# Attention maxima of the third head quad: eight ticks of six items, or seven ticks of up to seven

## The chip, the cores and the metric

The kernel runs on one core of one Trainium2 chip. The metric is the device time of one execution in microseconds (us); lower is better.

## What is computed

Four sequences of 1024 tokens with 256 features go through a state-space layer, a feed-forward layer with binarized weights, an attention layer and a mixture of 15 experts, each with a residual and a layer norm behind it. The change touches the attention layer alone:

```python
q = proj(Wq) * scale ; k = proj(Wk) ; v = proj(Wv)      # 16 heads of 16
causal = j <= i ; local = causal & (j >= i - 64)
w = softmax(where(mask, q @ k.T, -1e30)) ; out = w @ v   # heads 0-7 causal, heads 8-15 local
```

## The kernel before

The attention phase handles four heads at a time, a *quad*. A sequence has four quads; their order is global, local, global, local (by `ORDER` and `GLOBAL`), so there are 16 quads Q = 4b + p for sequence b = 0 to 3. For each quad, TensorE (PE) first projects queries and keys and splits them into three bf16 parts, which go out to a scratch tensor in memory and come back as stacks of six row groups (`a_qs`, `a_ks`; twelve transfers of 128 KB, six issued by SyncE in `fill_stacks`, six by GpSimd in `fill_keys`). The stacks live in a ring of three.

Softmax takes two passes over the scores. In the first, `scores1` on PE computes the scores of one *item* (a stretch of up to 512 keys for 128 queries, or two local stretches) into one of two PSUM banks, and VectorE (DVE) takes the row maximum of it in `maxima`. Item n may enter its bank only when DVE is through with item n-2 (`max_done`). A global quad has 48 items: per head 128, 256, 384, 512 keys, then 512+128, 512+256, 512+384 and 512+512. When all are done, `maxima_end` signals, PE turns the maxima over (`turn_maxima`, L1629), and they go into three further rows of the stack. In the second pass `scores2` computes scores minus maxima, ScalarE (ACT) takes the exponential, and `values` multiplies with v.

All of it is written out by hand as *ticks*, 26 in a sequence: 9 for the first quad, 4 for the second, 9, 4. In tick l every engine goes through its part in program order. PE: for each of four heads, `scores2` of the next tick's step, then a share of the tick's first-pass items (of six items 1, 2, 1 and 2; of seven 1, 2, 2 and 2), with `turn_maxima` behind the second head; then projections, if the tick has any; then `values`. DVE: two items, then `remainder`, `add_residual` or `invert` as the tables say, then the other items, then `raise_keys`, `maxima_rest` and `maxima_end`.

Tables by tick say what else stands in one. `MAX_AT` gives the first-pass items: ticks 2 to 9 those of the third quad of the same sequence (Q = 4b + 2), 11 to 14 of the fourth, 15 to 22 of the next sequence's first, 24 to 27 (the last two are ticks 0 and 1 of the next sequence) of its second. `FILL_AT` has the stack of the third quad filled in tick 25 of the sequence before; its first item waits for all twelve transfers:

```python
if item == 0:
    pe.wait_ge(stacked[Q % RING], (Q // RING + 1) * STACK_LOADS)
    pe.wait_ge(stacked_keys[Q % RING], (Q // RING + 1) * STACK_LOADS)
```

`TURN_AT` turns the second quad's maxima in tick 2. `QK_AT` projects in ticks 3, 4, 7, 8, 15, 16, 20 and 21, and `OUT_AT` the output in 6, 9, 10 and 11 (not in the first sequence). In the first sequence DVE also sets rows of a stack to one (`raise_keys`, L2097) at the end of tick 1, ahead of `maxima_end`.

Of the kernel before, what the change touches and what calls it, by code (L numbers as in the profile page):

```python
# [1354 lines left out]
def attn_phase(nc, XN, XT, P, ident, wqk, wv, wo, bo, masks, R, router_w, router_b, pads, slots):  # L1355
# [30 lines left out]
    def queries(j, chunk):  # L1386

        first = max(j * 128, chunk * CH)
        return first, (chunk + 1) * CH - first

    def max_base(Q):
        return (Q // 4) * sum(MAX_COUNT) + sum(MAX_COUNT[:Q % 4])

    MAX_AT = {}
    for first, offset, each, ticks in ((2, 2, 6, 8), (11, 3, 4, 4), (15, 4, 6, 8), (24, 5, 4, 4)):
        for k in range(ticks):
            MAX_AT[first + k] = (offset, each * k, each)

    def maxima_at(b, l):

        if l in (0, 1):
            offset, first, each = MAX_AT[26 + l]
            Q = 4 * (b - 1) + offset
        elif l in MAX_AT:
            offset, first, each = MAX_AT[l]
            Q = 4 * b + offset
        else:
            return 0, []
        return Q, list(range(first, first + each)) if 0 <= Q < NQ else []
# [64 lines left out]
    with ctx:  # L1474
# [143 lines left out]
        def _(pe):  # L1618
# [56 lines left out]
            def scores1(Q, items):  # L1675

                for item in items:
                    at = max_base(Q) + item
                    bank = MAXIMA + at % 2
                    q, k = qs[Q % RING], ks[Q % RING]  # L1680
# [3 lines that stand above are left out]
                    if at >= 2:  # L1684

                        pe.wait_ge(max_done, at - 1)
                    if GLOBAL[Q % 4]:
                        h, n = divmod(item, len(MAX_GLOBAL))
                        t, first, keys = MAX_GLOBAL[n]
                        last = nc.tensor.matmul(P[:, bank, 0:keys], q[0:ROWS, h, t * 128:(t + 1) * 128],  # L1690
                                                k[0:ROWS, h, first:first + keys], start=True, stop=True)
                    else:
                        h, n = divmod(item, QT // 2)
                        for t in (2 * n, 2 * n + 1):
                            col = (t % 2) * 192
                            cut = WIN if t == 0 else 0
                            last = nc.tensor.matmul(P[:, bank, col + cut:col + 192], q[0:ROWS, h, t * 128:(t + 1) * 128],
                                                    k[0:ROWS, h, t * 128 - WIN + cut:(t + 1) * 128],
                                                    start=True, stop=True)
                    last.then_inc(s1_ready, 1)  # L1700
# [71 lines left out]
            def logits(l):  # L1772
                if l == 18:
                    pe.wait_ge(max_done, max_base(NQ - 1) + MAX_COUNT[3])
                pe.wait_ge(side_free, SIDE_JOB["flip", (NB - 2, {18: (0, 1), 20: (1, 1)}[l])] + 1)
                first = LOGITS_AT[l]
                last = logits_pe(nc, R, P[:, MAXIMA, (first - 16) * 16:(first - 12) * 16], XT, range(first, first + 4))
                if l == 20:
                    last.then_inc(R.logits_ready, 1)
# [220 lines left out]
        def _(dve):  # L2000
# [28 lines left out]
            def maxima(Q, items):  # L2029
                for item in items:  # L2030
                    at = max_base(Q) + item
                    bank = MAXIMA + at % 2
                    dve.wait_ge(s1_ready, at + 1)
                    if GLOBAL[Q % 4]:
                        h, n = divmod(item, len(MAX_GLOBAL))
                        t, first, keys = MAX_GLOBAL[n]
                        dst = mx[Q % 2][:, h, t:t + 1] if t < 4 else mx2[Q % 2][:, h, t - 4, first // CH:first // CH + 1]
                        if first + keys == (t + 1) * 128:
                            nc.vector.tensor_tensor_reduce(P[:, bank, 0:keys], P[:, bank, 0:keys], causal[:, CH - keys:CH],  # L2039
                                                           1.0, LOWEST, ALU.add, ALU.max, dst).then_inc(max_done, 1)  # L2040
                        else:
                            nc.vector.tensor_reduce(dst, P[:, bank, 0:keys], axis=AX.X, op=ALU.max).then_inc(max_done, 1)  # L2042
                    else:
                        h, n = divmod(item, QT // 2)
                        for t in (2 * n, 2 * n + 1):
                            cut = WIN if t == 0 else 0
                            at_col = (t % 2) * 192 + cut
                            scores = P[:, bank, at_col:at_col + 192 - cut]
                            last = nc.vector.tensor_tensor_reduce(scores, scores, mask[:, 1, cut:192], 1.0, LOWEST,
                                                                  ALU.add, ALU.max, mx[Q % 2][:, h, t:t + 1])  # L2050
                        last.then_inc(max_done, 1)
# [486 lines left out]
def block_kernel(nc, T, out):  # L2538


    bc_scratch = nc.dram_tensor("bc_scratch", [2 * NS, CH], FP32, kind="Internal").ap()
    slots = [nc.dram_tensor(f"e_xs{part}", [PART_TILES[part] * SLOT, D], FP32, kind="Internal").ap()
             for part in range(PARTS)]
    ctx = ExitStack()
    with ctx:
        XN = ctx.enter_context(nc.sbuf_tensor("XN", [128, TOK // 128, D], FP32))
        ident = ctx.enter_context(nc.sbuf_tensor("ident", [128, 128], FP32))
        P = ctx.enter_context(nc.psum_tensor("P", [128, 8, CH], FP32))
        ident_loaded = ctx.enter_context(nc.semaphore("ident_loaded"))
        with nc.Block() as block:  # L2550
            @block.sync
            def _(sync):
                sync.dma_start(ident[:, :], T["eye"]).then_inc(ident_loaded, 16)
                sync.wait_ge(ident_loaded, 16)
        mamba_phase(nc, XN, P, ident, T["x_tok"], T["x_feat"], T["m_w_in"], T["m_conv_w"], T["m_conv_b"],
                    T["m_w_x"], T["m_w_dt"], T["m_b_dt"], T["m_a_log"], T["m_w_out"], bc_scratch,
                slots)
        XT = ctx.enter_context(nc.sbuf_tensor("XT", [128, 2, TOK], FP32))
        ffn_phase(nc, XN, XT, P, ident, T["f_w1"], T["f_b1"], T["f_w2"], T["f_b2"])
        R = Routing(lambda name, shape, dt=FP32: ctx.enter_context(nc.sbuf_tensor(name, shape, dt)),  # L2560
                    lambda name: ctx.enter_context(nc.semaphore(name)))
        attn_phase(nc, XN, XT, P, ident, T["a_wqk"], T["a_wv"], T["a_wo"], T["a_bo"], T["a_masks"],
                   R, T["e_rw"], T["e_rb"], T["e_pads"], slots)
        moe_phase(nc, XN, XT, P, ident, T["e_w"], T["e_b1"], T["e_b2"], R, slots, out)
# [75 lines left out]
```

## Time and profile before

| | |
|---|---|
| time, median of 3 runs | 2434.64 us (2424.91, 2434.64, 2435.93) |
| profiled execution, its own time | 2429.45 us |
| its span, first to last instruction | 2427.4 us |
| mean granted PE clock | 0.925 |
| attention phase in it | about 1260 to 1950 us |
| PE busy over the span | 1989.8 us (82%) |

The profile is of one execution. Rows of the timeline give a start, a duration and what was idle ahead of it; a chain of equal instructions is merged into one row (x2, x16), and matmuls overlap, so a row's duration can exceed the distance to the next start.

### The profile page before, as it was taken

The numbers are of one execution on the slowest core, as the hardware profiler recorded it, in microseconds if no ns is written. First come the engines' busy times: TensorE is split into PE (matmuls) and PEld (weight loads), VectorE is DVE, ScalarE is ACT, GpSimd is POOL, SyncE is SP. The second block draws the span as 40 slices with busy tenths as digits, with TensorE's granted clock in tenths as the row PEclk, the third lists the DMA queues.
The fourth block names the chain that finished last, engine by engine and source line by source line (L and its number), as shares of the span: only waits on it lengthen the run. The fifth ranks groups of instructions, "written<-read, shape, count | busy, mean of one in ns | idle before, by whom it ended". The sixth has DMA issues, their size and how long they took to land. (4 is left out here: it accounts for less than half of the span.)

```text
span 2427.4 us, 29674 instructions
## 1 busy us (share of the span) xinstructions
PE 1989.8 (82%) x8682; PEld 1127.8 (46%) x8700; DVE 1581.5 (65%) x3332; ACT 1177.4 (49%) x1864; POOL 1329.2 (55%) x1222
## 2 busy tenths in 40 slices
PE   6888878797979696659965788888878959999993
PEld 2333333333334343137852243543545546888882
DVE  1889988898989898963654755555554533222485
ACT  4574838484747565437741454464453511333330
POOL 1888888897979797946731222222231157300475
PEclk9899999899989899989987899999998979999997
DMA  4322130404040504020013344424342026444573
GB/s 178 123 96 94 60 131 36 154 36 155 14 176 1 188 2 180 0 72 18 18 33 69 65 87 76 80 50 76 63 85 45 12 86 244 151 138 135 182 239 121
DMA packets 91612, 228.78 MB, mean 94 GB/s; under 512 B 20209, under 2 KB 37249, under 8 KB 82881
## 3 DMA queue, kind: packets, MB, share of 16 engines
q1 hardware_dynamic: 73216, 188.71, 23.9%
q0 software_dynamic: 13824, 37.77, 6.9%
q8 instruction: 62, 1.02, 0.2%
q10 hardware_dynamic: 4416, 0.53, 0.2%
q14 instruction: 94, 0.76, 0.1%
HBM read 152.11 MB, written 69.99 MB: 91 GB/s over the span
## 5 line engine op out<-in xcount | busy, mean ns | idle before, releaser
L925 POOL TENSOR_TENSOR m_dbu<-m_u,m_bc 128x512 f32<-128x512 f32 x512 | 637.2, 1274 | 4.5 <-POOL m_u L919 3.4
L704 PE MATMUL P<-m_g,ident 128*128 128x512 f32 x1024 | 517.2, 638 | 142.2 <-DVE m_g L1003 140.2
L831 ACT ACTIVATE P<-m_z,a_neg 128x512 f32<-128x512 f32 x512 | 336.3, 683 | 342.5 <-DVE m_g L1003 189.1
L704 PEld LDWEIGHTS P<-m_g,ident 128*128 128x128 f32 x1024 | 189.0, 197 | 445.1 <-DVE m_g L1003 255.5
L1828 ACT ACTIVATE a_pT<-P 128x512 f32<-128x512 f32 (+1 forms) x416 | 217.2, 562 | 222.5 <-PE P L1728 80.3
L1003 DVE TENSOR_TENSOR m_g<-P,m_bc 128x512 f32<-128x512 f32 x384 | 257.6, 671 | 13.1 <-PE P L704 13.1
L994 DVE TENSOR_TENSOR_SCAN P<-P,m_dbu 128x512 f32<-128x512 f32 x192 | 228.7, 1218 | 43.2 <-ACT P L831 27.3
L994 DVE TENSOR_TENSOR_SCAN P<-P,m_state,m_dbu 128x512 f32<-128x512 f32 x192 | 239.3, 1277 | 20.6 <-POOL m_dbu L925 12.7
L905 POOL TENSOR_TENSOR m_g<-m_h,m_bc 128x512 f32<-128x512 f32 x128 | 164.3, 1284 | 112.8 <-PE P L704 59.8
L2431 POOL DMA_INDIRECT e_late<-e_ys,r_index x96 | 97.1, 1011 | 214.5 <-DMA e_ys<-e_y 186.3
L1690 PE MATMUL P<-a_ks,a_qs 96*128 96x512 bf16 (+3 forms) x384 | 133.6, 356 | 89.5 <-DVE a_mx L2042 29.4
L2039 DVE CUSTOM_DVE_ANT_0 P<-P,a_causal 128x128 f32<-128x128 f32 (+3 forms) x256 | 124.8, 497 | 99.4 <-PE P L1690 97.9
L2345 PE MATMUL P<-e_wts,e_hT 128*128 (+1 forms) x736 | 179.1, 383 | 1.4 <-DVE XN L2470 1.4
L1955 POOL TENSOR_TENSOR a_parts<-a_rest,a_parts 128x512 bf16<-128x512 f32 x32 | 36.9, 1155 | 252.8 <-ACT a_parts L1851 252.8
L2042 DVE TENSOR_REDUCE a_mx<-P 128x1 f32<-128x512 f32 x128 | 88.3, 690 | 98.1 <-PE P L1690 95.8
L2345 PEld LDWEIGHTS P<-e_wts,e_hT 128*128 128x128 f32 x736 | 138.9, 191 | 25.8 <-issue 5.6
L2478 DVE COPY e_y<-P 128x512 f32<-128x512 f32 x76 | 52.4, 690 | 148.5 <-PE P L2345 148.4
L2328 PE MATMUL P<-e_xT,e_w_up 128*128 128x256 f32 x608 | 143.8, 379 | 0.0
L194 POOL DMA_INDIRECT e_xs<-XN,r_index x96 | 93.6, 975 | 61.6 <-issue 28.2
L1718 PE MATMUL P<-a_qs,a_ks 99*128 99x512 bf16 (+3 forms) x384 | 119.4, 344 | 9.5 <-DMA a_qs<-a_mparts 4.8
L1690 PEld LDWEIGHTS P<-a_ks,a_qs 96*128 96x128 bf16 x384 | 38.1, 100 | 176.0 <-DVE a_mx L2039 80.5
L2328 PEld LDWEIGHTS P<-e_xT,e_w_up 128*128 128x128 f32 x608 | 109.7, 190 | 11.8
(314 smaller groups left out, 3619.6 us busy)
## 6 DMA issues: line engine op xcount, KB each, us to landing
m_bc<-bc_scratch SPq DMA_DIRECT2D x64, 1024.0 KB, 6.7
e_xin<-e_xs SPq DMA_DIRECT2D x76, 256.0 KB, 2.9
e_ys<-e_y SPq DMA_DIRECT2D x76, 256.0 KB, 2.1
e_xs<-m_blank SPq DMA_DIRECT2D x8, 1600.0 KB, 13.8
a_scratch<-a_parts SPq DMA_DIRECT2D x16, 768.0 KB, 3.4
a_qs<-a_scratch SPq DMA_DIRECT2D x96, 128.0 KB, 5.0
a_ks<-a_scratch POOLq DMA_DIRECT2D x96, 128.0 KB, 5.0
e_wts<-in_e_w SPq DMA_DIRECT2D x16, 512.0 KB, 3.7
```

The lines of the kernel that those rows point to most:

```text
L704: nc.tensor.matmul(P[:, Y[dt % 2], :], ident[:, :], g[:, r, :], start=(q == 0 and r == 0), stop=(q == 3 and r == 3)).then_inc(summed, 1)
L831: nc.scalar.activation(P[:, r, :], delta[half][:, dt, :], ACT.Exp, scale=a_neg[:, dt, q * 4 + r:q * 4 + r + 1]).then_inc(dA_ready, 1)
L905: nc.gpsimd.tensor_tensor(g[:, 3, :], h3[:, :], bc[:, NS + q * 4 + 3, :], ALU.mult).then_inc(g_pool, 1)
L925: nc.gpsimd.tensor_tensor(dbu[:, r, :], du[half][:, dt, :], bc[:, q * 4 + r, :], ALU.mult).then_inc(dbu_ready, 1)
L994: nc.vector.tensor_tensor_scan(out, P[:, r, :], dbu[:, r, :], initial, ALU.mult, ALU.add).then_inc(h_ready, 1)
L1003: nc.vector.tensor_tensor(g[:, r, :], P[:, r, :], bc[:, NS + q * 4 + r, :], ALU.mult).then_inc(g_dve, 1)
L1690: last = nc.tensor.matmul(P[:, bank, 0:keys], q[0:ROWS, h, t * 128:(t + 1) * 128], k[0:ROWS, h, first:first + keys], start=True, stop=True)
L1718: last = nc.tensor.matmul(P[:, bank, col:col + count], k[0:ROWS + 3, h, j * 128:(j + 1) * 128], q[0:ROWS + 3, h, first:first + count], sta ...
L1828: nc.scalar.activation(pT[T % 2][:, h, 0:count], P[:, unit % 3, 0:count], ACT.Exp).then_inc(p_ready, 1)
L2039: nc.vector.tensor_tensor_reduce(P[:, bank, 0:keys], P[:, bank, 0:keys], causal[:, CH - keys:CH], 1.0, LOWEST, ALU.add, ALU.max, dst).then ...
L2328: last = nc.tensor.matmul(P[:, 2 + i % 2, m * width:(m + 1) * width], lhsT, rhs, start=(k == 0), stop=(k == 1))
L2345: last = nc.tensor.matmul(sums, hT[i % 2][:, k, a * 128:(a + 1) * 128], rhs, start=(k == 0), stop=(kind == "routed" and k == 1))
```

## The change

The third quad's items no longer begin in tick 2. They take ticks 3 to 8 by sevens and tick 9 with six, in the same order; tick 9 ends with the same item as before, in the same tick.

```diff
+    SEVENS = [(3, 0, 7), (4, 7, 7), (5, 14, 7), (6, 21, 7), (7, 28, 7), (8, 35, 7), (9, 42, 6)]
+
 ...
     for first, offset, each, ticks in ((2, 2, 6, 8), (11, 3, 4, 4), (15, 4, 6, 8), (24, 5, 4, 4)):
         for k in range(ticks):
             MAX_AT[first + k] = (offset, each * k, each)
+
+    for tick, at, count in SEVENS:
+        MAX_AT[tick] = (2, at, count)
+    del MAX_AT[2]
```

The instructions themselves are the same; their places change. Line numbers of the changed kernel are 6 higher behind the table. On PE, tick 2 of the second sequence before: L1718 is `scores2`, L1690 a first-pass item, L1629 the turned maxima, L1757 `values`.

```order
L1718 MATMUL P<-a_qs,a_ks 128x512
L1690 MATMUL P<-a_ks,a_qs 128x128
L1718 MATMUL P<-a_qs,a_ks 128x512
L1690 MATMUL P<-a_ks,a_qs 128x256
L1690 MATMUL P<-a_ks,a_qs 128x384
L1629 MATMUL P<-ident,a_mx 128x128
L1718 MATMUL P<-a_qs,a_ks 128x512
L1690 MATMUL P<-a_ks,a_qs 128x512
L1718 MATMUL P<-a_qs,a_ks 128x512
L1690 MATMUL P<-a_ks,a_qs 128x512
L1690 MATMUL P<-a_ks,a_qs 128x128
L1757 MATMUL P<-a_pT,a_vpad 17x256 x8
```

The first item stands behind one `scores2`, and all the rest of the tick behind it. Now, from the same place of PE on (L1724 is `scores2`, L1635 the turned maxima, L1763 `values`, L1696 an item):

```order
L1724 MATMUL P<-a_qs,a_ks 128x512 x2
L1635 MATMUL P<-ident,a_mx 128x128
L1724 MATMUL P<-a_qs,a_ks 128x512 x2
L1763 MATMUL P<-a_pT,a_vpad 17x256 x8
L1724 MATMUL P<-a_qs,a_ks 128x512
L1696 MATMUL P<-a_ks,a_qs 128x128
L1724 MATMUL P<-a_qs,a_ks 128x512
L1696 MATMUL P<-a_ks,a_qs 128x256
L1696 MATMUL P<-a_ks,a_qs 128x384
L1724 MATMUL P<-a_qs,a_ks 128x512
L1696 MATMUL P<-a_ks,a_qs 128x512 x2
L1724 MATMUL P<-a_qs,a_ks 128x512
```

The whole of tick 2 and the first `scores2` of tick 3 now stand ahead of the first item. On DVE, in the same tick 2 before (L2039 an item with a mask and the read of its result, L2042 one without, L2071 `invert`, L2063 and L2066 `maxima_rest`):

```order
L2039 ISA P,a_mx<-P,a_causal 128x256
L2039 ISA a_mx 128x1
L2071 RECIPROCAL a_den_pack<-a_den_pack 128x32
L2039 ISA P,a_mx<-P,a_causal 128x384
L2039 ISA a_mx 128x1
L2039 ISA P,a_mx<-P,a_causal 128x512
L2039 ISA a_mx 128x1
L2042 TENSOR_REDUCE a_mx<-P 128x1
L2039 ISA P,a_mx<-P,a_causal 128x128
L2039 ISA a_mx 128x1
L2063 SCALAR_TENSOR_TENSOR a_mrest<-P,a_mparts 32x128
L2066 MEMSET a_spare 128x1
```

`invert` and `maxima_rest` stand between and behind the items. On DVE at the same place now (L2065 `maxima_end` of the second quad, L2077 `invert`, L2069 and L2072 `maxima_rest`, L2045 and L2048 items):

```order
L2065 MEMSET a_spare 128x1
L2077 RECIPROCAL a_den_pack<-a_den_pack 128x32
L2069 SCALAR_TENSOR_TENSOR a_mrest<-P,a_mparts 32x128
L2072 MEMSET a_spare 128x1
L2045 ISA P,a_mx<-P,a_causal 128x128
L2045 ISA a_mx 128x1
L2045 ISA P,a_mx<-P,a_causal 128x256
L2045 ISA a_mx 128x1
L2045 ISA P,a_mx<-P,a_causal 128x384
L2045 ISA a_mx 128x1
```

Both now come ahead of every item of the third quad. On PE in tick 4 before, six items stand ahead of the projection L1637:

```order
L1718 MATMUL P<-a_qs,a_ks 128x512
L1690 MATMUL P<-a_ks,a_qs 128x128
L1718 MATMUL P<-a_qs,a_ks 128x512
L1690 MATMUL P<-a_ks,a_qs 128x256
L1690 MATMUL P<-a_ks,a_qs 128x384
L1718 MATMUL P<-a_qs,a_ks 128x512
L1690 MATMUL P<-a_ks,a_qs 128x512
L1718 MATMUL P<-a_qs,a_ks 128x512
L1690 MATMUL P<-a_ks,a_qs 128x512
L1690 MATMUL P<-a_ks,a_qs 128x128
L1637 MATMUL P<-XT,a_wqk_sb 128x512 x2
```

And now seven, other ones of the same quad, ahead of the projection L1643:

```order
L1724 MATMUL P<-a_qs,a_ks 128x512
L1696 MATMUL P<-a_ks,a_qs 128x256
L1724 MATMUL P<-a_qs,a_ks 128x512
L1696 MATMUL P<-a_ks,a_qs 128x512
L1696 MATMUL P<-a_ks,a_qs 128x384
L1724 MATMUL P<-a_qs,a_ks 128x512
L1696 MATMUL P<-a_ks,a_qs 128x512 x2
L1724 MATMUL P<-a_qs,a_ks 128x512
L1696 MATMUL P<-a_ks,a_qs 128x128
L1696 MATMUL P<-a_ks,a_qs 128x256
L1643 MATMUL P<-XT,a_wqk_sb 128x512 x2
```

The third head has two items where it had one, and the projection stands behind one item more.

## Rows read from the trace of the kernel before

**Rows 1.** The page: busy time, share of the span and instructions of each engine.

```profile
PE 1989.8 (82%) x8682; PEld 1127.8 (46%) x8700; DVE 1581.5 (65%) x3332; ACT 1177.4 (49%) x1864; POOL 1329.2 (55%) x1222
```

**Rows 2.** Groups, attention phase: line, engine, count | busy us, mean ns | idle before, releasers.

```profile
L1690 PE MATMUL P<-a_ks,a_qs 96*128 96x512 bf16 (+3 forms) x384 | 133.6, 356 | 89.5 <-DVE a_mx L2042 29.4 <-DMA a_qs<-a_scratch 20.0 <-DVE a_mx L2039 19.5
L2039 DVE CUSTOM_DVE_ANT_0 P<-P,a_causal 128x128 f32<-128x128 f32 (+3 forms) x256 | 124.8, 497 | 99.4 <-PE P L1690 97.9
...
L2042 DVE TENSOR_REDUCE a_mx<-P 128x1 f32<-128x512 f32 x128 | 88.3, 690 | 98.1 <-PE P L1690 95.8
```

**Rows 3.** PE's timeline, second sequence, ticks 2 to 4: start, us, instruction, idle.

```profile
1496.82 0.39 PE L1718 MATMUL P<-a_qs,a_ks 99*128 99x512 bf16 x1
1504.39 0.29 PE L1690 MATMUL P<-a_ks,a_qs 96*128 96x128 bf16 x1 [7.18 <-DMA a_qs<-a_scratch]
...
1516.17 0.39 PE L1718 MATMUL P<-a_qs,a_ks 99*128 99x512 bf16 x1
```

**Rows 4.** PE's timeline, third sequence, from the first item to tick 4.

```profile
1659.36 0.27 PE L1690 MATMUL P<-a_ks,a_qs 96*128 96x128 bf16 x1 [6.01 <-DMA a_qs<-a_scratch]
...
1662.72 1.91 PE L1757 MATMUL P<-a_pT,a_vpad 128*17 128x256 f32 x16
1664.56 0.39 PE L1718 MATMUL P<-a_qs,a_ks 99*128 99x512 bf16 x1
...
1667.89 1.88 PE L1637 MATMUL P<-XT,a_wqk_sb 128*128 128x512 f32 x4
...
1670.68 0.39 PE L1718 MATMUL P<-a_qs,a_ks 99*128 99x512 bf16 x1
```

**Rows 5.** PE's timeline, fourth sequence, the first item and tick 4.

```profile
1816.45 0.29 PE L1690 MATMUL P<-a_ks,a_qs 96*128 96x128 bf16 x1 [6.83 <-DMA a_qs<-a_scratch]
...
1827.76 0.39 PE L1718 MATMUL P<-a_qs,a_ks 99*128 99x512 bf16 x1
```

**Rows 6.** DMA issues from 1488 to 1505 us: count, KB each, median us to landing.

```profile
a_qs<-a_scratch SPq DMA_DIRECT2D x6, 128.0 KB, 9.4
a_ks<-a_scratch POOLq DMA_DIRECT2D x6, 128.0 KB, 9.5
```

**Rows 7.** PE's timeline, fourth sequence, tick 15, which holds no items.

```profile
1908.15 0.60 PE L1718 MATMUL P<-a_qs,a_ks 99*128 99x512 bf16 x2
...
1910.54 0.82 PE L1718 MATMUL P<-a_qs,a_ks 99*128 99x512 bf16 x3
```

**Rows 8.** Windows: length, busy time by engine, granted PE clock, DMA share, GB/s.

```profile
1508.00:1512.00 4.00, 3.73 (x23) 1.05 (x16) 1.97 (x9) 1.37 (x3) 0.42 (x1) 0.64 0.04 8
...
1659.40:1664.50 5.10, 5.10 (x26) 1.54 (x26) 3.48 (x14) 1.94 (x4) 0.00 (x0) 0.50 0.02 3
1664.60:1670.60 6.00, 5.22 (x26) 1.54 (x22) 3.62 (x9) 3.04 (x6) 0.42 (x1) 1.00 0.15 37
```

**Rows 9.** DVE's timeline, first sequence, the end of tick 1.

```profile
1360.16 3.47 DVE L2097 MEMSET a_ks<- 3x4096 bf16 x1 [0.91 <-issue]
```

**Rows 10.** PE's timeline, first sequence, tick 2.

```profile
1362.99 0.22 PE L1690 MATMUL P<-a_ks,a_qs 96*128 96x128 bf16 x1 [3.29 <-issue]
...
1364.36 0.42 PE L1629 MATMUL P<-ident,a_mx 128*128 128x128 f32 x1
1364.58 0.63 PE L1718 MATMUL P<-a_qs,a_ks 99*128 99x512 bf16 x1
...
1366.71 1.45 PE L1757 MATMUL P<-a_pT,a_vpad 128*17 128x256 f32 x16
1368.09 0.39 PE L1718 MATMUL P<-a_qs,a_ks 99*128 99x512 bf16 x1
```

**Rows 11.** PE's timeline, first sequence, the end of tick 5.

```profile
1383.54 0.92 PE L1690 MATMUL P<-a_ks,a_qs 96*128 96x512 bf16 x2 [0.74 <-DVE a_mx L2042]
1384.38 1.74 PE L1757 MATMUL P<-a_pT,a_vpad 128*17 128x512 f32 x8
```

**Rows 12.** PE's timeline, second sequence, the end of tick 5.

```profile
1526.35 1.05 PE L1757 MATMUL P<-a_pT,a_vpad 128*17 128x512 f32 x8
```

## The prediction

> **What bounds the kernel now.** I read the page first: PE is busy 82% of the span, more than any other engine [rows 1], and since every engine works through the attention phase in one fixed order, a place where PE stands idle there is paid in full. The page's chain of work does not reach back into this phase, so I went on to the groups of instructions by line. The first-pass items (L1690) had 89.5 us of PE idle time ahead of them in the 384 matmuls. Two things ended it: DVE's maxima (29.4 and 19.5 us), because an item must wait for the one two before it, and the transfers that fill the stack (20.0 us) [rows 2].
>
> PE's timeline shows where those 20.0 us lie: in tick 2 of the second, third and fourth sequence, ahead of the third quad's first item, 7.18, 6.01 and 6.83 us [rows 3, 4, 5]. The twelve transfers of 128 KB take a median of 9.4 to 9.5 us each to land [rows 6]. In the first sequence the same place waits 3.29 us [rows 10].
>
> The windows show a second cost of that wait. After it PE runs at a granted clock of 0.50, the 1.2 GHz level, until 1664.5 in the third sequence, 5.1 us after the first item, and then at 1.00 [rows 8]. In the second sequence the window 1508 to 1512 has a mean of 0.64: 72% of it at the lower level, so up to about 1510.9, 6.5 us after the item.
>
> **What the change removes.** The fill is issued before tick 2, by events of ticks 23 to 25 that stay as they are, so I take the landing as fixed and count from it. Call it L: 1504.39, 1659.36 and 1816.45. Before, only one `scores2` of tick 2 stood ahead of the wait; the rest of tick 2 and all of tick 3 followed L, and tick 4 began 11.78, 11.32 and 11.31 us after L [rows 3, 4, 5].
>
> Now all of tick 2 stands ahead of the wait. A tick of the same step without items is to be seen in the fourth sequence's tick 15, turned maxima included: 1910.54 − 1908.15 = 2.39 us [rows 7]. So it fits into the old wait. L came 7.57 us after tick 2's start in the second sequence [rows 3], and by the waits 6.4 and 7.2 us in the others; with tick 3's first `scores2`, PE would still stand idle for some 5.0, 3.8 and 4.6 us. The wait gets shorter but does not go.
>
> After L there is left, now: tick 3 with seven items, without its first `scores2`. I build it from the third sequence. From the first item to `values`, six items with three `scores2` and the turned maxima took 1662.72 − 1659.36 = 3.36 us at the lower clock. A seventh item adds DVE's time for one: (124.8 + 88.3)/384 = 0.555 us [rows 2]; the turned maxima, 0.22 us in the first sequence [rows 10], are gone. That is 3.7 us. Projection and `values` of tick 3 take 1670.68 − 1667.89 = 2.79 us at the full clock. If the clock rises as long after L as before, 5.15 us, then 1.45 us of these run at half, doing 0.73, and 2.06 us are left: tick 4 begins 7.2 us after L. In the second sequence, with 6.5 us, 2.8 us at half do 1.4 and 1.4 are left: 7.9 us. The gain up to tick 4 is 11.78 − 7.9, 11.32 − 7.2 and 11.31 − 7.2: 3.9, 4.1 and 4.1, together **12.1 us**.
>
> **What it adds.** Ticks 4 to 8 get one item more each. While a tick's items run, PE waits for DVE: in the first sequence's tick 5 the last pair of items waited 0.74 us [rows 11]. So I price an item at DVE's 0.555 us, not at PE's own 0.22 us for a matmul of 512 columns (three take 0.82, two 0.60 [rows 7]). Five of them in three sequences: 15 × 0.555 = **8.3 us** given back. Bounds: if PE's own pace counted, 15 × 0.22 = 3.3 us; if each brought three times the items' mean idle time for DVE besides, (29.4 + 19.5)/384 = 0.13 us, because wide items now meet in other ticks, 15 × 0.95 = 14 us. I take the middle, since the 0.555 are measured over the same items.
>
> **The first sequence.** There the next thing is late. DVE's memset of the key rows runs until 1360.16 + 3.47 = 1363.63 [rows 9], and `maxima_end`, for which the turned maxima wait, stands behind it. PE would get through two `scores2` of tick 2 and wait for that instead of the fill: to about 1363.8. Before, the rest of tick 2 from the turned maxima on took 1368.09 − 1364.36 = 3.73 us [rows 10], with three items in it. Without them: the turned maxima 0.22, two `scores2` at 0.44 (the lower clock, twice 0.22) and `values` 1.38, or 2.5 us; tick 3 begins at 1366.3 instead of 1368.09, a gain of 1.8. Six added items cost 3.3. The first sequence loses **1.5 us** (between a gain of 0.5 by PE's pace and a loss of 4).
>
> **What moves at no cost.** `invert` and `maxima_rest` come ahead of the items on DVE, in a stretch where DVE has nothing else. `invert` waits for a small transfer; behind it on DVE stands `maxima_rest`, and on ACT the sending of the inverses. If that transfer is slow among the fill's, all of them wait, but so does PE, for L. Three transfers of maxima rows and the inverses now go out while the fill is still landing. They are a few rows against 1.5 MB [rows 6], and I price the delay of L at nothing, with 0.5 us in each of the three sequences as the bound.
>
> **The sum.** −12.1 + 8.3 + 1.5 = **−2.3 us**: 2429.45 for the profiled execution becomes 2427.2. The median of the runs shown is 5.2 us above that execution, so on it the forecast is 2434.64 − 2.3 = **2432.3 us**. The three runs lie 11 us apart, about 0.45%, so half a percent (12 us) is about what a measurement can tell from no change, and I expect less than that.
>
> **Rivals.**
> *The clock does not fall, or rises sooner*, since the wait is shorter. Then tick 3 after L takes its full-clock time, 1670.68 − 1664.56 = 6.12, plus 0.56, less its first `scores2` 0.23: 6.45, against 7.2 to 7.9. That is 0.75 to 1.45 a sequence, some 3 us in all: 2429. For it: after the shorter wait of the first sequence `values` took 1.38 us, against 1.84 in the third. Against: 3.8 to 5 us of idle time are left, more than those 3.29.
>
> *The added items cost nothing*, because ticks with a projection or output have slack I do not see. At PE's pace the 8.3 are 3.3 and the 1.5 a small gain: −9 us, 2425. Against it stands the idle time ahead of the items [rows 2].
>
> *Denser ticks let the clock fall more often*, the one that ends slower. In the first sequence's tick 5 there was no DMA wait, only waits for DVE, and `values` took 1.74 us there against 1.05 in the second sequence [rows 11, 12]: 0.7 us for one such fall, with the tick after it perhaps 1.5. Seven items lengthen these stretches by a sixth. At 1 to 1.5 us, two or three falls in all bring the sum to zero; two more in each sequence are eight, 8 to 12 us: 2438 to 2442. Against: the same tick of the second sequence, with the same waits, did not fall [rows 12]. A page of the Trainium skill has such a rule: short idle stretches between groups of matmuls that cycle through PSUM banks make the clock go up and down, at a cost in throughput ("TensorE: Matmul & The Clock Gate", section "A second HAM failure mode: psum-queue depth-cycling"). By that rule the sum would be that of this rival; rows 11 agree, rows 12 do not.
>
> *The wait only moves*: L itself comes later by the small transfers, or an item costs 0.95. The 12.1 become 10.6, the 8.3 become 14, the 1.5 become 4: +7 us, 2442 at worst, 2437 at the middle.
>
> **Chances.** Forecast (between 4 us gained and 1 lost) 0.45, clock stays up 0.17, items free 0.1, more falls 0.13, wait moves 0.15. The bounds reach from about 9 us faster to 7 or 8 slower; with the spread of the runs around a median the range is 2422 to 2443. Faster by over 0.5% needs free items and a clock that stays up together, and a lucky median: 0.08. Slower by over 0.5% needs falls in every sequence: 0.07. That leaves 0.85.
>
> **What the profile would show.** Right: in tick 2 of the last three sequences 2.4 us without items; the wait for the fill at 3.8 to 5 us ahead of tick 3's first item, the landing as long after tick 2's start as now (7.6, 6.4, 7.2 us); tick 4 starting 7 to 8 us after the landing; ticks 4 to 8 each about half a microsecond longer; in the first sequence a wait for the turned maxima up to the memset's end. Wrong: ticks 4 to 8 at their old length, or longer by 1 us and more with a granted clock of 0.5 in them; a landing that comes later; new waits in tick 10, where the third quad's maxima are turned.

## The result: slower by 0.65%, and the profile after

The changed kernel took 2447.03 us (median of 6 runs, 2444.62 to 2449.22) against 2430.22 us for the kernel before (6 runs, 2424.91 to 2435.93): a ratio of 1.0065, 95% interval 1.0047 to 1.0082. Run again, the same kernel came to 1.0044 (below). Its profiled execution took 2446.22 us, its span 2444.3 us, 16.9 us more than before.

The trace shows differences ahead of the change too. I compare by where PE's first `scores2` of a tick starts (in a tick of a local quad, its first L1728, or L1734 after the change). Tick 2 of the first sequence, the first place at which anything stands differently, starts at 1368.14 us instead of 1359.31: 8.8 us later already. From there to tick 11 of the last sequence, behind the last moved item, it is 540.0 us instead of 530.5. So the changed ticks cost **9.5 us** in this trace; 8.8 us lie ahead of them, and 1.4 come back behind. The two ends, before and after:

```profile
1359.31 0.39 PE L1718 MATMUL P<-a_qs,a_ks 99*128 99x512 bf16 x1
...
1889.81 0.25 PE L1728 MATMUL P<-a_qs,a_ks 99*128 99x192 bf16 x1
```

```profile
1368.14 0.60 PE L1724 MATMUL P<-a_qs,a_ks 99*128 99x512 bf16 x2
...
1908.09 0.25 PE L1734 MATMUL P<-a_qs,a_ks 99*128 99x192 bf16 x1
```

PE's timeline of the changed kernel, second sequence: tick 2, tick 3 with the wait, the start of ticks 4 and 5 (columns as in [rows 3]).

```profile
1509.47 0.61 PE L1724 MATMUL P<-a_qs,a_ks 99*128 99x512 bf16 x2
...
1511.86 0.39 PE L1724 MATMUL P<-a_qs,a_ks 99*128 99x512 bf16 x1
1517.04 0.29 PE L1696 MATMUL P<-a_ks,a_qs 96*128 96x128 bf16 x1 [4.80 <-DMA a_qs<-a_scratch]
...
1525.06 0.39 PE L1724 MATMUL P<-a_qs,a_ks 99*128 99x512 bf16 x1
...
1528.11 0.39 PE L1696 MATMUL P<-a_ks,a_qs 96*128 96x512 bf16 x1 [0.93 <-DVE a_mx L2045]
...
1529.35 0.28 PE L1696 MATMUL P<-a_ks,a_qs 96*128 96x256 bf16 x1 [0.47 <-DVE a_mx L2045]
1529.47 1.88 PE L1643 MATMUL P<-XT,a_wqk_sb 128*128 128x512 f32 x4
...
1532.27 0.39 PE L1724 MATMUL P<-a_qs,a_ks 99*128 99x512 bf16 x1
```

Tick 2 takes 2.39 us, as forecast; the wait is 4.80 us instead of 7.18 [rows 3]; the landing is 7.57 us after tick 2's start, as before; tick 4 begins 8.02 us after it, where I had 7.9. In this sequence that half of the forecast held. Then the groups of the attention phase:

```profile
L1696 PE MATMUL P<-a_ks,a_qs 96*128 96x512 bf16 (+3 forms) x384 | 134.9, 361 | 86.7 <-DVE a_mx L2048 32.6 <-DVE a_mx L2045 24.5 <-DMA a_ks<-a_scratch 10.5
L2045 DVE CUSTOM_DVE_ANT_0 P<-P,a_causal 128x128 f32<-128x128 f32 (+3 forms) x256 | 124.6, 500 | 103.8 <-PE P L1696 101.4
...
L2048 DVE TENSOR_REDUCE a_mx<-P 128x1 f32<-128x512 f32 x128 | 88.3, 690 | 85.0 <-PE P L1696 82.9
```

DVE's work is the same [rows 2]; PE's idle time ahead of the items hardly fell (89.5 to 86.7 us), because 8.2 us more of it is now waiting for DVE (32.6 + 24.5 against 29.4 + 19.5).

Where that turns into time, third sequence, PE in tick 4:

```profile
1682.26 0.39 PE L1724 MATMUL P<-a_qs,a_ks 99*128 99x512 bf16 x1
...
1685.31 0.39 PE L1696 MATMUL P<-a_ks,a_qs 96*128 96x512 bf16 x1 [0.93 <-DVE a_mx L2045]
...
1686.55 0.28 PE L1696 MATMUL P<-a_ks,a_qs 96*128 96x256 bf16 x1 [0.47 <-DVE a_mx L2045]
1686.67 3.07 PE L1643 MATMUL P<-XT,a_wqk_sb 128*128 128x512 f32 x4
...
1691.11 0.39 PE L1724 MATMUL P<-a_qs,a_ks 99*128 99x512 bf16 x1
```

The tick took 8.85 us. Before it took 6.20: in the second sequence from 1516.17 [rows 3] to 1522.37 (below). PE waits for DVE ahead of two items, and then the projection takes 3.07 us, where the second sequence's tick 4 has 1.88: the clock is down. The windows of tick 3 behind the landing and of tick 4 in the second sequence, and of tick 4 in the third (columns as in [rows 8]):

```profile
1517.00:1525.00 8.00, 7.67 (x22) 2.16 (x22) 4.22 (x15) 3.02 (x6) 0.42 (x1) 0.60 0.17 40
1525.10:1532.20 7.10, 5.47 (x27) 1.51 (x23) 4.39 (x14) 3.47 (x6) 2.27 (x2) 1.00 0.00 0
...
1682.30:1691.00 8.70, 7.07 (x27) 1.71 (x23) 4.39 (x14) 3.47 (x6) 3.46 (x2) 0.80 0.00 1
```

The same tick 4, the same work, the same two waits of 0.93 and 0.47 us, and no transfer to wait for: 7.2 us at a granted clock of 1.00, 8.8 us at a mean of 0.80. So the two waits alone do not decide whether the clock falls; what does is not shown. The fall lies behind the stretch with the two waits, in which PE was busy for 0.90 of 2.30 us; this is the second of these windows of the third sequence's tick 4:

```profile
1682.30:1684.30 2.00, 1.77 (x11) 0.48 (x7) 1.50 (x4) 1.44 (x3) 0.00 (x0) 1.00 0.00 0
1684.30:1686.60 2.30, 0.90 (x5) 0.26 (x5) 2.26 (x8) 0.89 (x3) 0.00 (x0) 1.00 0.01 4
1686.60:1688.40 1.80, 1.80 (x4) 0.81 (x5) 0.63 (x4) 0.46 (x1) 1.27 (x2) 0.67 0.00 0
1688.40:1691.00 2.60, 2.60 (x10) 0.15 (x8) 0.00 (x0) 0.69 (x1) 2.19 (x1) 0.57 0.00 0
```

Before, tick 4 stood at 1.00 in both sequences; the first fence has the end of the second sequence's tick 4, the next the windows:

```profile
1522.37 0.39 PE L1718 MATMUL P<-a_qs,a_ks 99*128 99x512 bf16 x1
```

```profile
1516.20:1522.30 6.10, 5.06 (x26) 1.39 (x22) 3.50 (x13) 3.37 (x6) 2.94 (x2) 1.00 0.03 11
1670.70:1676.80 6.10, 5.06 (x26) 1.41 (x22) 3.51 (x13) 3.37 (x6) 2.93 (x2) 1.00 0.03 12
```

What the tick costs at the full clock can be read from DVE. An item waits for the one two before it, so PE's last item of tick 4 starts when DVE is through with the fourth item before, and with the fifth now. DVE in the third sequence's tick 4, before:

```profile
1673.12 0.73 DVE L2039 CUSTOM_DVE_ANT_0 P<-P,a_causal 128x512 f32<-128x512 f32 x1
1673.77 0.14 DVE L2039 DVE_READ_ACCUMULATOR2_ANT a_mx<- 128x1 f32 x1
```

And now:

```profile
1685.73 0.70 DVE L2045 CUSTOM_DVE_ANT_0 P<-P,a_causal 128x512 f32<-128x512 f32 x1
1686.35 0.14 DVE L2045 DVE_READ_ACCUMULATOR2_ANT a_mx<- 128x1 f32 x1
```

From the tick's start that is 1673.91 − 1670.68 = 3.23 us [rows 4] before, and 1686.49 − 1682.26 = 4.23 now: 1.00 us more, and the tick at the full clock is 1.01 us longer (7.21 against 6.20).

In the first sequence the turned maxima wait for `maxima_end` behind DVE's memset, 3.99 us:

```profile
1368.14 0.60 PE L1724 MATMUL P<-a_qs,a_ks 99*128 99x512 bf16 x2
1372.73 0.30 PE L1635 MATMUL P<-ident,a_mx 128*128 128x128 f32 x1 [3.99 <-DVE a_spare L2065]
...
1375.38 0.61 PE L1724 MATMUL P<-a_qs,a_ks 99*128 99x512 bf16 x1
```

### The profile page after: what moved, and what is told of

Its sections match the earlier page's. It is cut to its first block and busy times, and to the rows that moved or that the text cites. A ratio compares the mean times of both kernels' runs of the same rounds, so it can differ in the third digit from the quotient of the medians.

```text
span 2444.3 us, 29674 instructions
## 1 busy us (share of the span) xinstructions
PE 2007.1 (82%) x8682; PEld 1134.3 (46%) x8700; DVE 1584.0 (65%) x3332; ACT 1178.4 (48%) x1864; POOL 1328.9 (54%) x1222
## 5 line engine op out<-in xcount | busy, mean ns | idle before, releaser
L1696 PE MATMUL P<-a_ks,a_qs 96*128 96x512 bf16 (+3 forms) x384 | 134.9, 361 | 86.7 <-DVE a_mx L2048 32.6
L2045 DVE CUSTOM_DVE_ANT_0 P<-P,a_causal 128x128 f32<-128x128 f32 (+3 forms) x256 | 124.6, 500 | 103.8 <-PE P L1696 101.4
L2048 DVE TENSOR_REDUCE a_mx<-P 128x1 f32<-128x512 f32 x128 | 88.3, 690 | 85.0 <-PE P L1696 82.9
L1724 PE MATMUL P<-a_qs,a_ks 99*128 99x512 bf16 (+3 forms) x384 | 119.5, 347 | 9.8 <-DMA a_qs<-a_mparts 4.9
L1696 PEld LDWEIGHTS P<-a_ks,a_qs 96*128 96x128 bf16 x384 | 38.2, 100 | 172.9 <-DVE a_mx L2045 82.2
```

## The experiments

The theory after the result (A): the late start gains about what was forecast, but a seventh item costs a tick more than DVE's mean item, and in the denser ticks the clock falls. The rival (B): the loss is an accident of the run, or comes from what lies ahead. The table gives the ratio to the kernel before on the same chip with its 95% interval, and from each run's own profile the start of tick 2 of the first sequence (ahead of the change) and the distance D from there to tick 11 of the last; all in us.

| run | ratio | start | D |
|---|---|---|---|
| before | | 1359.3 | 530.5 |
| after | 1.0065 (1.0047 to 1.0082) | 1368.1 | 540.0 |
| again | 1.0044 (1.0023 to 1.0064) | 1363.9 | 540.5 |
| null | 0.9992 (0.9979 to 1.0006) | 1362.0 | 530.4 |
| early | 1.0080 (1.0053 to 1.0106) | 1368.8 | 551.5 |
| twelve | 1.0039 (1.0022 to 1.0056) | 1367.6 | 530.6 |
| fillers | 1.0040 (1.0019 to 1.0061) | 1370.2 | 537.3 |
| free_before | one run, 2406.82 | 1363.6 | 505.1 |
| free_after | one run, 2422.37 | 1362.1 | 520.4 |
| held | 0.9919 (0.9897 to 0.9941) | 1366.3 | 502.7 |
| held_after | 0.9926 (0.9908 to 0.9944) | 1364.2 | 505.3 |
| held_three | 0.9908 (0.9888 to 0.9929) | 1368.9 | 509.2 |

**again**: the changed kernel, no edit.

> The changed kernel once more, unaltered. Its first profile is 16.9 us longer than that of the kernel before, but only about 9 us of that arise in the ticks whose items moved; 8.8 us are there already at tick 2 of the first sequence, ahead of any moved item. Theory A (density): the moved items cost 9 us every time, and what lies ahead of them is chance: the distance from tick 2 of the first sequence to the end of the last sequence's tick 10 is again 9 us longer than before, and the start of that tick 2 comes anywhere between 0 and 9 us later. Theory B (an accident of the run): the attention part too falls back to within 3 us of before, and the ratio to 1.002 or less.

D is 540.5, 10.0 us above before; the start came 4.6 us later. Theory A holds for the attention ticks, and B falls. Tick 4 was 8.8 us long in all four sequences here.

**null**: the change's table, with the old numbers.

```diff
-    SEVENS = [(3, 0, 7), (4, 7, 7), (5, 14, 7), (6, 21, 7), (7, 28, 7), (8, 35, 7), (9, 42, 6)]
+    SEVENS = [(2, 0, 6), (3, 6, 6), (4, 12, 6), (5, 18, 6), (6, 24, 6), (7, 30, 6), (8, 36, 6), (9, 42, 6)]
 ...
-    del MAX_AT[2]
```

> The kernel before, with the table written as the change writes it but with sixes from tick 2, so that every item stands where it stood. Theory A (the change costs about 10 us in the attention ticks, and what lies ahead of them differs by chance): the same time as before, ratio 0.998 to 1.002, and the distance from tick 2 of the first sequence to tick 11 of the last one 530 us, as before, whatever comes ahead of it. If instead the later start of that tick 2 in all profiles of edited kernels (1363.9 to 1370.2 us against 1359.3) belongs to any edit, it starts at 1364 or later here too and the kernel is 5 to 9 us slower.

No difference, and D is 530.4. The start at 1362.03 and tick 11's at 1892.48 are in PE's timeline:

```profile
1362.03 0.39 PE L1723 MATMUL P<-a_qs,a_ks 99*128 99x512 bf16 x1
...
1892.48 0.25 PE L1733 MATMUL P<-a_qs,a_ks 99*128 99x192 bf16 x1
```

So D repeats within 0.1 us where nothing moves, and the start differs by some us from profile to profile. That 0.1 is partly luck: ticks 2 to 10 of the third sequence took 67.7 us here against 65.6 before, with a fall of the clock in ticks 5 and 6, and other ticks made it up. So 2 us more or less in one sequence of a single trace show nothing.

**early**: the density without the late start.

```diff
-    SEVENS = [(3, 0, 7), (4, 7, 7), (5, 14, 7), (6, 21, 7), (7, 28, 7), (8, 35, 7), (9, 42, 6)]
+    SEVENS = [(2, 0, 7), (3, 7, 7), (4, 14, 7), (5, 21, 7), (6, 28, 7), (7, 35, 7), (8, 42, 6)]
 ...
-    del MAX_AT[2]
+    del MAX_AT[9]
```

> Density alone: sevens in ticks 2 to 7, six in tick 8, none in tick 9. The third quad's first item still stands in tick 2, so the wait for the fill stays as before (7.2, 6.0, 6.8 us). Theory A (a seventh item costs 0.74 us in a tick, as between the two traces, and the denser stretches let the clock fall at some 1.6 us a sequence): tick 2 +0.6, ticks 3 to 7 +3.7, falls +1.6, tick 9 without items -2.9: +3.0 a sequence, 12 us slower than before. At 0.555 an item and no falls: +0.5 a sequence, 2 us slower. If density cost only PE's pace of 0.22 an item: 6 us faster than before.

D is 21.0 us longer, more than the 12 expected. The direction is theory A's, the size is not: ticks 2 and 3 of the first sequence alone took 20.6 us instead of 14.9, with the clock down over most of them (means of 0.65 and 0.51), and tick 4 of the other three 9.1 instead of 6.2. The wait stayed (second sequence, PE):

```profile
1524.57 0.29 PE L1696 MATMUL P<-a_ks,a_qs 96*128 96x128 bf16 x1 [6.64 <-DMA a_qs<-a_scratch]
```

**twelve**: the late start with old density, the six items put into tick 9.

```diff
-    SEVENS = [(3, 0, 7), (4, 7, 7), (5, 14, 7), (6, 21, 7), (7, 28, 7), (8, 35, 7), (9, 42, 6)]
+    SEVENS = [(3, 0, 6), (4, 6, 6), (5, 12, 6), (6, 18, 6), (7, 24, 6), (8, 30, 6), (9, 36, 12)]
```

> The late start alone, as far as it goes: ticks 3 to 8 have six items as before, and tick 9 has twelve. Theory A: the gain from tick 2 stays (about 4.3 us in each of the last three sequences, 1.8 in the first), and the six items cost 0.6 to 0.74 each in one tick, 3.6 to 4.4: the sum within 2 us of before, if the clock stays up in tick 9; with a fall there, up to 1.9 us more a sequence, 8 us slower. A theory in which the later start itself does the harm (the small transfers, the order on DVE) has it as slow as the changed kernel, 9 us and more.

D is 530.6, as theory A has it: in this trace the late start as such does no harm. Ticks 4 to 8 of the first three sequences were 28.7 to 32.7 us, at the full clock throughout; tick 9 of the second took 11.73 us instead of 8.76, 0.5 us an item, and of the third, with a fall of the clock, 13.91. Yet the timed runs are 0.39% slower than before, 9 to 10 us, and its profiled execution is its third fastest of ten, with a late start besides. The mean granted clock of the ten is 0.916, that of the kernel before beside them 0.921, so more time at the lower level belongs to it. Whether it fell in tick 9 or ahead of the change can't be seen, since the other nine left no trace; this stays open, and with it whether a late start of the old density is free.

**fillers**: matmuls of zeros where PE waits for DVE.

```diff
+            def filler(count):
+                for _ in range(count):
+                    nc.tensor.matmul(P[:, ACC, :], zeros[:, 0:128], zeros[:, :], start=False, stop=False)
 ...
+    FILLERS = {(l, h): 1 for l in range(4, 9) for h in (1, 2, 3)}
 ...
                     if step_at(T + 1):
                         scores2(T + 1, h)
+                    if 0 <= b < NB:
+                        filler(FILLERS.get((l, h), 0))
```

> The changed kernel with matmuls of zeros added into the running sums (512 columns, one behind each of three heads' scores in ticks 4 to 8, 15 a sequence), which change no value. They stand where PE waits for DVE 0.8 to 1.8 us a tick. Theory A with clock falls as part of the price: the granted clock stays at 1.00 in ticks 4 to 8, and some 5 to 7 us of the loss come back against the changed kernel. If the loss is DVE's pace alone: nothing comes back, or up to 0.2 us a filler is added, 0 to 13 us slower than the changed kernel.

Inconclusive. Ticks 4 to 8 took 34.4, 38.2, 38.2 and 47.3 us against 33.9, 37.6, 37.7 and 49.8 in the changed kernel: ticks at the full clock got up to 0.2 us longer, and the clock still fell once in ticks 4 to 8 of each of the first three sequences, in the third in other ticks (5 and 6) than in the changed kernel's trace. Three more matmuls a tick were not enough to hold it, so the run does not show that PE's idle time is what lets it fall.

**free_before** and **free_after**: the wait taken away from both kernels. The second half of the stack's columns is left out in the last three sequences.

```diff
+                    some = slice(0, CH if Q % 4 == 2 and Q > RING else SEQ)
-                    sync.dma_start(qs[Q % RING][rows, :, :], src).then_inc(stacked[Q % RING], 16)
+                    sync.dma_start(qs[Q % RING][rows, :, some], src[:, :, some]).then_inc(stacked[Q % RING], 16)
 ...
+                    some = slice(0, CH if Q % 4 == 2 and Q > RING else SEQ)
-                    nc.gpsimd.dma_start(ks[Q % RING][rows, :, :], src).then_inc(stacked_keys[Q % RING], 16)
+                    nc.gpsimd.dma_start(ks[Q % RING][rows, :, some], src[:, :, some]).then_inc(stacked_keys[Q % RING], 16)
```

> The kernel before, but the fills of the third quad's stack in the second, third and fourth sequence move half of their columns (the other half keeps old scores' rows), so that they land early. Theory A: the wait in tick 2 goes to zero, tick 2 takes 5 to 5.6 us instead of 11.6 to 12.8, and the clock stays up: 7 us gained in each of three sequences.

> The same in the changed kernel. Theory A: with no wait to fill there is nothing to gain from the later start, and the density shows alone: against the other kernel with early fills tick 2 is 2.6 to 3.2 us shorter, tick 3 0.6 longer, ticks 4 to 8 3.7 longer, falls of the clock 0 to 1.6: 1 to 3 us longer in each of the last three sequences. A theory in which the loss comes from the small transfers or from L has both kernels equal here.

This pair, one execution each, separates the two halves of the change. Without the wait the kernel before gains 25 us in D, and the changed one is 15.2 us behind it. In the last three sequences ticks 2 and 3 took 10.0 to 11.3 us in free_before and 8.6 in free_after; ticks 4 to 8 took 34.0, 32.3 and 42.1 against 37.6, 38.6 and 49.1. PE in the second sequence of free_after, tick 2 to 5:

```profile
1501.31 0.61 PE L1725 MATMUL P<-a_qs,a_ks 99*128 99x512 bf16 x2
...
1503.70 0.39 PE L1725 MATMUL P<-a_qs,a_ks 99*128 99x512 bf16 x1
...
1509.88 0.39 PE L1725 MATMUL P<-a_qs,a_ks 99*128 99x512 bf16 x1
...
1514.35 3.41 PE L1644 MATMUL P<-XT,a_wqk_sb 128*128 128x512 f32 x4
...
1518.67 0.39 PE L1725 MATMUL P<-a_qs,a_ks 99*128 99x512 bf16 x1
```

No wait for a transfer is left, and tick 4 still takes 8.79 us, the projection 3.41 at the lower clock. It did so in all four sequences of free_after (8.84, 8.80, 8.54, 8.55) and in one of free_before (7.89, the others 6.20), so the fall is not new with the seventh item, only more frequent. That one, PE in free_before's second sequence:

```profile
1511.17 0.39 PE L1719 MATMUL P<-a_qs,a_ks 99*128 99x512 bf16 x1
...
1514.51 3.63 PE L1638 MATMUL P<-XT,a_wqk_sb 128*128 128x512 f32 x4
...
1519.06 0.39 PE L1719 MATMUL P<-a_qs,a_ks 99*128 99x512 bf16 x1
```

The expected 1 to 3 us a sequence were too little for the third (3.6) and the fourth sequence (7.5), whose ticks 7 and 8 hold the router's logits.

**held**: the kernel before, with the last two items of a tick put behind work for which PE does not need DVE: one behind the projections, one behind `values`. It holds for all ticks of six items that turn no maxima, those of the first quad (16 to 22) too, but not for ticks 8 and 9 of the last sequence.

```diff
+    def split_at(b, l, items):
+        late = len(items) > 5 and not 4 * b + TURN_AT.get(l, -NQ * 2) in range(NQ) and (b, l) not in ((NB - 1, 8), (NB - 1, 9))
+        return (items[:-2], items[-2:]) if late else (items, [])
 ...
-                    scores1(Q1, items[h * len(items) // 4:(h + 1) * len(items) // 4])
+                    scores1(Q1, now[h * len(now) // 4:(h + 1) * len(now) // 4])
 ...
+                scores1(Q1, held[:1])
                 if logits_at(b, l) is not None:
 ...
                 if step_at(T):
                     values(T)
+                scores1(Q1, held[1:])
```

> The kernel before with the last two items of a tick of six put later on PE: one behind the tick's projections, one behind values (not in ticks that turn maxima, nor in ticks 8 and 9 of the last sequence). If what an item costs is PE's wait for DVE's pace, then PE no longer waits there: ticks 3 to 9 and 16 to 22 get about 1 us shorter each, 40 to 50 us in all, and the clock falls less. If ticks are bound by PE's own work, 0 to 10 us.

It is 0.8% faster than before, and D is 27.8 us shorter, between the two figures; 15.8 of them lie in ticks 2 to 10, the other 12 in ticks 15 to 23. PE in tick 4 of the second sequence:

```profile
1512.64 0.38 PE L1722 MATMUL P<-a_qs,a_ks 99*128 99x512 bf16 x1
...
1514.53 0.39 PE L1694 MATMUL P<-a_ks,a_qs 96*128 96x512 bf16 x1
1515.25 1.98 PE L1641 MATMUL P<-XT,a_wqk_sb 128*128 128x512 f32 x4 [0.34 <-DVE a_spare L2034]
1517.08 0.38 PE L1694 MATMUL P<-a_ks,a_qs 96*128 96x512 bf16 x1
1517.39 1.05 PE L1761 MATMUL P<-a_pT,a_vpad 128*17 128x512 f32 x8
1518.37 0.23 PE L1694 MATMUL P<-a_ks,a_qs 96*128 96x128 bf16 x1
1518.44 0.38 PE L1722 MATMUL P<-a_qs,a_ks 99*128 99x512 bf16 x1
```

Both late items start without a wait for DVE, and the tick is 5.80 us instead of 6.20; others gained up to 0.9. Tick 10 pays some back (8.23 instead of 6.90), since the last item now ends at the tick's edge and the turned maxima wait for it. The clock did not fall in ticks 4 to 8 of the first three sequences, although tick 5 of the second keeps a wait for DVE of 0.96 us. Those five ticks of the second sequence (columns as in [rows 8]), here and in held_after:

```profile
1512.64:1542.16 29.52, 26.85 (x157) 12.06 (x156) 19.37 (x59) 14.20 (x26) 7.60 (x8) 1.00 0.28 64
```

```profile
1510.00:1542.80 32.80, 28.33 (x162) 12.39 (x161) 22.07 (x66) 14.48 (x26) 8.01 (x9) 1.00 0.26 57
```

**held_after** and **held_three**: the changed table with two, and with three of a tick's seven items put later (for three, the split is `(items[:4], items[4:])`).

> The changed kernel's table with the last two items of a tick put later on PE, as in the run that did so with the table before (502.7 us from tick 2 of the first sequence to tick 11 of the last). Theory A (the price of a seventh item is DVE's pace where PE waits for it, plus falls of the clock): with five items ahead of the projections the price falls to 0.5 us or less in ticks 4 to 8 and the clock stays up, so the late start gains 3 to 4 us in each of the last three sequences, gives 2.5 back, and loses 1 in the first: 498 to 503 us. If density costs 0.75 us wherever the items stand: 507 us or more.

> The same with three of a tick's seven items put later, one behind the projections, two behind values. Theory A: no wait for DVE grows ahead of the projections, a seventh item costs 0.2 to 0.4 us: 495 to 500 us, the fastest of all. If the two behind values only make the next tick's first item wait for DVE, it is no better than with two: 500 to 505 us.

Both miss their expectations. With two items held ticks 4 to 8 take 32.9 us in the second and third sequence against 29.6 in held: 0.66 us for a seventh item; with three, 31.95: 0.47. The clock stayed up there, so this is the pace alone. Against the gain in ticks 2 and 3 of the last three sequences (2.6 to 3.0 us each with two held, 1.6 to 2.8 with three) nothing is left: 505.3 and 509.2 against 502.7. In time the three are alike (intervals from 0.9888 to 0.9944). They beat both kernels; the table of the change adds nothing to them. They also part the density from the fall: the same sevens, with two of a tick's items behind the projections, brought no fall in these ticks.

## Why the prediction was wrong

**The late start** was right in its mechanism and nearly in its size. Ticks 2 and 3 became 0.9, 3.8, 4.4 and 2.0 us shorter in the four sequences, 11.1 us, where my steps (12.1 for three sequences; 1.8 less one item of 0.56 for the first) give 13.3. The landing, counted from tick 2's start, did not move by more than 0.8 us. The shortfall is mostly the fourth sequence: there the clock stayed at its lower level to the end of tick 3, 0.50 from 1832.0 to 1840.8, and the 7.2 us from the landing to tick 4 became 9.2:

```profile
1831.85 0.29 PE L1696 MATMUL P<-a_ks,a_qs 96*128 96x128 bf16 x1 [4.57 <-DMA a_qs<-a_scratch]
...
1841.03 0.39 PE L1724 MATMUL P<-a_qs,a_ks 99*128 99x512 bf16 x1
```

**The step that failed** is "So I price an item at DVE's 0.555 us". In ticks 4 to 8 I gave back 20 × 0.555 = 11.1 us; the trace has 4.3, 5.3, 5.4 and 6.5, or 21.5. Two parts can be told apart. At the full clock ticks 4 to 8 took 7.21, 5.74, 8.20, 7.34 and 7.56 us (the last four in the third sequence, the first in the second) against 6.20, 4.96, 7.43, 6.83 and 6.88: 0.75 us an item, 15 us for twenty. DVE's mean duration is not its price: with seven items PE's last one waits for DVE's fifth instead of its fourth, and tick 4 also got wider items in place of narrow ones ahead of it, so PE's waits there were 0.93 and 0.47 us. My upper bound of 0.95 covered this part; I chose the middle. The other 6.5 us are, by this estimate, falls of the clock, some 1.6 us each (8.85 against 7.21 in the same tick): one in each of the first three sequences and more in the fourth, where the kernel before had one in the first. The sum had no term for them; they stood among the rivals. With both parts an item cost 1.08 us, beyond that bound.

**The rivals.** "Denser ticks let the clock fall more often" is what happened beside the price, and I had given it 0.13; its price of 1 to 1.5 us a fall was near, its two more in each sequence were about twice what came. Free_after bears out its condition: the clock fell in tick 4 of four of four sequences, with no wait for a transfer ahead of it, against one of four at the old density. The Trainium skill's rule, which I had set beside it ("TensorE: Matmul & The Clock Gate", section "A second HAM failure mode: psum-queue depth-cycling"), is that PE's short idle times between groups of matmuls that cycle through PSUM banks make the clock go up and down. The trace agrees so far that items go round two PSUM banks and the clock fell behind waits of 0.93 and 0.47 us; that these waits are the cause is not shown, since the second sequence's tick 4 had the same waits at 1.00, and the fillers did not hold the clock. "The wait only moves" was nearer in its price of an item (0.95 against 0.75 at the full clock) and wrong in its cause: no landing came more than 0.1 us later after tick 2's start. "The added items cost nothing" fell, and so did "the clock does not fall": after the shorter wait of 4.80 us tick 3 still ran at a mean of 0.60 up to 1525.

**The total.** The prediction was 2.3 us faster, the two traces show 9.5 to 10 slower: 21.5 given back, 11.1 gained, the rest in the ticks around them. The further 7 us of the first measurement I do not put down to the change: they have no place in the changed ticks, the null run starts tick 2 of the first sequence 2.7 us later than before with the same program, the others up to 11 us, and again measures 0.44% where the first measured 0.65%. The mean granted clock ahead of that place was 0.92 before and 0.90 after. That chance alone makes up these 7 us is not shown; every other profile starts there later than the one of before. I counted the spread between runs of before, but not that two kernels' runs can differ by it in one direction; the median that I started from, 2434.64 of three runs, became 2430.22 with six.

## What to carry to other kernels

When work that two engines hand back and forth is packed more densely, price an added piece by the tick's measured length with and without it, not by the mean duration of the slower engine's instruction. Count besides on falls of PE's clock: here tick 4 waited half a microsecond more for DVE, and in most sequences a fall of some 1.6 us followed, though what sets it off is not shown. To shorten such a tick, put the last pieces behind work that does not need the slower engine, instead of moving pieces between ticks: that gave 20 us here, where the changed table only exchanged one wait for another. Compare two traces from the first place at which the programs differ.

## What the runs showed of the hardware that was not expected

PE's granted clock fell to its lower level, 1.2 GHz, for a part of the third sequence's tick 4 (means of 0.67 and 0.57 in its last two windows), a tick whose longest idle stretch was 0.93 us; tick 4 of free_after's second sequence has the same two waits, 0.93 and 0.47 us, and the same mean of 0.80. The second sequence's tick 4 of the changed kernel has them too and stayed at 1.00. A wait of 4.80 us instead of 7.18 did not spare the tick behind it the lower clock (a mean of 0.60). The same program's way to one place of the code, 1.36 ms into it, differed by 2.7 us between two profiles (before and null), and by 4.3 us between after and again, while the 530 to 540 us behind that place repeated within 0.1 us for the one pair and 0.5 for the other, with differences of up to 2.8 us in single sequences that offset each other.
